# A transformer decoder block on eight cores: the list of units that all engines walk is laid anew

**Profile.** The page is one execution under the profiler, slowest core; times in us unless marked ns, Lnnn a source line. Parts: engine busy times, 40 slices in busy tenths (PEclk is TensorE's granted clock), DMA queues, the critical chain, the costliest instruction groups (busy, mean ns, idle before and its releaser), DMA issues.

```text
span 254.6 us, 4746 instructions; the slowest of 8 cores (252.8 to 255.3 us)
## 1 busy us (share of the span) xinstructions
PE 188.5 (74%) x1692; PEld 161.5 (63%) x1692; DVE 205.9 (81%) x437; ACT 104.5 (41%) x236; POOL 121.3 (48%) x125
## 2 busy tenths in 40 slices
PE   0049557576686999969999999999998797580703
PEld 0038353554475788969977889899988686460501
DVE  0499699999997999898889889656898686969581
ACT  3044373453184278652243744433531333332211
POOL 3234788668859867869541175134104226203000
PEclk9999965799998699995999999999999799866575
DMA  4996547884632028286410110200000000000001
GB/s 113 248 309 194 179 149 181 174 191 124 170 90 64 32 77 228 82 172 143 131 34 6 21 42 4 58 3 13 20 3 3 3 0 21 0 0 16 0 0 32
DMA packets 24416, 21.20 MB, mean 83 GB/s; under 512 B 16370, under 2 KB 20314, under 8 KB 24394
## 3 DMA queue, kind: packets, MB, share of 16 engines
q1 hardware_dynamic: 23850, 19.47, 29.0%
q0 software_dynamic: 544, 1.44, 2.2%
HBM read 15.88 MB, written 4.51 MB: 80 GB/s over the span
## 4 chain that ended last, share of the span: by engine, by line
DVE 44%; PE 33%; POOL 11%; issue 10%; ACT 2%; DVEq 0%; ACTq 0%; POOLq 0%
PE slot L519 7%; PE slot L590 7%; DVE rope L1209 5%; DVE rope L1210 4%; POOL rope_sums L1000 3%; DVE row_max_a L1225 3%; PE slot L743 2%; DVE split L365 2%; DVE wqk_lo L1119 2%; PE slot L571 2%; PE slot L543 2%; DVE ffn_rows L1079 2%; PE slot L563 2%; PE slot L601 2%; DVE ffn_rows L1133 1%
## 5 line engine op out<-in xcount | busy, mean ns | idle before, releaser
L519 PE MATMUL slot<-xT_hi,wqk_hi 128*128 128x200 f16 x80 | 23.5, 294 | 13.9 <-ACT rope L851 5.5
L590 PE MATMUL slot<-V,probs 100*100 100x68 f32 x256 | 27.8, 269 | 1.8 <-ACT probs L872 1.8
L590 PEld LDWEIGHTS slot<-V,probs 100*100 100x100 f32 x256 | 26.9, 184 | 2.7 <-issue 2.2
L1000 POOL TENSOR_TENSOR rope_sums<-rope 128x200 f32<-128x200 f32 x20 | 18.5, 923 | 16.8 <-DVE rope L1210 16.3
L970 POOL TENSOR_TENSOR ffn_rows<-ffn_rows 128x512 f32<-128x512 f32 (+2 forms) x8 | 11.6, 1450 | 27.1 <-DVE ffn_rows L1079 27.1
L519 PE MATMUL slot<-xT_lo,wqk_hi 128*128 128x200 f16 x80 | 23.5, 294 | 0.0
L519 PE MATMUL slot<-xT_hi,wqk_lo 128*128 128x200 f16 x80 | 23.4, 293 | 0.0
L1209 DVE TENSOR_TENSOR rope<-rope,cosT 128x400 f32<-128x400 f32 x20 | 16.7, 833 | 4.0 <-ACT rope L851 4.0
L519 PEld LDWEIGHTS slot<-xT_hi,wqk_hi 128*128 128x128 f16 x80 | 9.3, 117 | 16.1 <-ACT rope L851 6.1
L987 POOL TENSOR_TENSOR rstd<-var_eps,half 100x1 f32<-100x1 f32 (+1 forms) x10 | 7.4, 744 | 24.3 <-DVE var_eps L1158 24.3
L543 PE MATMUL slot<-maskM,idb 100*100 100x400 bf16 x48 | 16.9, 352 | 2.2 <-issue 2.2
(11 more groups left out here) (205 smaller groups left out, 609.4 us busy)
## 6 DMA issues: line engine op xcount, KB each, us to landing
rotated_qk<-split SPq DMA_DIRECT2D x20, 200.0 KB, 2.4
QA<-rotated_qk SPq DMA_DIRECT2D x32, 100.0 KB, 3.0
XK<-in_woT SPq DMA_DIRECT2D x8, 256.0 KB, 3.7
QA<-in_wqkT SPq DMA_DIRECT2D x6, 256.0 KB, 7.5
maskT_m<-in_maskT SPq DMA_DIRECT2D x2, 625.0 KB
XK<-in_wqkT SPq DMA_DIRECT2D x4, 256.0 KB, 7.9
KA<-rotated_qk SPq DMA_DIRECT2D x8, 100.0 KB, 2.8
ffn_rows<-in_w_down SPq DMA_DIRECT2D x2, 352.0 KB, 3.3
```

Source lines behind the costliest of these rows:

```text
L519: ins = pe.matmul(out, a(x), b(y), start=(first and i == 0), stop=(last and i == len(pairs) - 1))
L590: ins = pe.matmul(tile(at, *t)[0:T, n // 4, (n % 4) * W:(n % 4) * W + W], PR[kind][:, p, n * T:(n + 1) * T], v, start=True, stop=True)
L1000: pool.tensor_tensor(rsum[:, k, 0, :], abcos[:, k, 0, :], ab[:, k, 1, :], ALU.subtract)
```

**Old kernel.**

| | us |
|---|---|
| median of 3 runs | 259.13 (258.80 to 259.46) |
| profiled execution, span of the page's core | 254.6 |
| spans of the eight cores in that execution | 252.8 to 255.3 |
| VectorE busy on the page's core | 205.9 (81%) |
| TensorE matmul busy | 188.5 (74%) |
| GpSimd busy | 121.3 (48%) |
| ScalarE busy | 104.5 (41%) |

**Reference program.**

```python
x = x + _L0_attn_ref(_layernorm(x), qkv_w, qkv_b, out_w, out_b, sinks)
#   qkv = x @ qkv_w.T + qkv_b ; q, k = rope(q), rope(k)
#   logits = q.k / 8, masked ; w = exp(logits - m) / (sum + exp(sink - m)) ; (w @ v) @ out_w.T + out_b
x = x + _L0_xattn_ref(_layernorm(x), ctx_512, Wq, Wkv_expand, Wout)
#   q = x @ Wq.T ; k, v = split(ctx @ Wkv_expand.T) ; causal softmax attention ; @ Wout.T
x = x + _L0_ffn_ref(_layernorm(x), w_gate, w_up, w_down, up_reorder_index, down_reorder_index)
#   qx, sx, sc = quantise(x[:, up_idx])         # scale by row maximum, round to fp8
#   g, u = qlinear(qx, w_gate)[:, down_idx], qlinear(qx, w_up)[:, down_idx]   # weights rounded by row as well
#   t = silu(g) * u ; y = qlinear(quantise(t[:, down_idx]), w_down)
```

**Modification.**

`ORDER` holds the same 327 units in another sequence. No instruction, buffer or wait helper differs, but everything that is derived from positions does: each engine's program order, the slot that a unit takes, which earlier unit it waits for, and the order in which DMAs are issued. Parts of both lists (old ones first):

```diff
@@ -60,69 +60,69 @@
 ORDER = (
-    (0, ('wload', 1)), (0, ('load',)), (0, ('wload', 10)), (0, ('zero',)), (0, ('wload', 3)), (0, ('wload', 2)),
-    (0, ('wload', 0)), (0, ('ln', 1)), (0, ('wload', 7)), (0, ('wsplit', 1)), (0, ('wsplit', 10)), (0, ('nrm', 1)),
-    (0, ('wsplit', 2)), (0, ('wsplit', 3)), (0, ('wload', 11)), (0, ('wsplit', 0)), (0, ('wload', 5)), (0, ('xT', 1)),
-    (0, ('wsplit', 7)), (0, ('wload', 6)), (0, ('wload', 9)), (0, ('onehot',)), (0, ('wload', 4)), (0, ('qk', 0)),
-    (1, ('load',)), (0, ('wload', 8)), (0, ('qk', 1)), (0, ('later',)), (0, ('wsplit', 6)), (0, ('wsplit', 5)),
-    (0, ('wsplit', 4)), (0, ('split', 0)), (0, ('qk', 2)), (0, ('split', 1)), (0, ('qk', 3)), (0, ('wload', 16)),
-    (0, ('count', 'd')), (0, ('count', 'u')), (1, ('ln', 1)), (0, ('split', 2)), (0, ('qk', 4)), (0, ('split', 3)),
-    (0, ('kload',)), (0, ('qk', 5)), (0, ('wsplit', 9)), (0, ('wload', 13)), (0, ('mask rows', 0)),
...
-    (0, ('M', 'a', 0, 0)), (0, ('qload', 2)), (1, ('qk', 0)), (1, ('qk', 1)), (0, ('ctxT',)), (0, ('qload', 3)),
-    (0, ('M', 'a', 1, 2)), (1, ('split', 2)), (0, ('wsplit', 13)), (0, ('wload', 12)), (1, ('qk', 4)),
-    (1, ('split', 3)), (1, ('cload',)), (1, ('qk', 5)), (0, ('wsplit', 15)), (0, ('wsplit', 14)), (1, ('split', 4)),
-    (0, ('M', 'a', 1, 3)), (1, ('qk', 6)), (0, ('round rows', 1)), (0, ('S', 'a', 0, 0)), (0, ('S', 'a', 0, 1)),
-    (0, ('mT', 'a', 1, 0)), (0, ('V', 'a', 0, 0)), (0, ('wsplit', 12)), (0, ('V', 'a', 0, 1)), (0, ('mask rows', 2)),
-    (1, ('split', 5)), (1, ('qk', 7)), (0, ('S', 'a', 0, 2)), (0, ('OT', 'a', 0, 0)), (1, ('split', 6)),
-    (0, ('wsplit', 16)), (0, ('turn rows', 1)), (0, ('S', 'a', 0, 3)), (0, ('scale rows', 2)), (0, ('wload', 19)),
-    (0, ('V', 'a', 0, 2)), (0, ('wload', 18)), (0, ('round rows', 2)), (0, ('wload', 21)), (0, ('OT', 'a', 0, 1)),
-    (0, ('mask rows', 3)), (0, ('S', 'a', 1, 0)), (0, ('V', 'a', 0, 3)), (0, ('OT', 'a', 0, 2)),
...
-    (1, ('qk', 9)), (0, ('mask rows', 4)), (1, ('qload', 2)), (0, ('wsplit', 21)), (0, ('Y', 'a', 0, 0)),
-    (1, ('split', 8)), (0, ('wsplit', 20)), (0, ('OT', 'a', 1, 0)), (0, ('V', 'a', 1, 2)), (0, ('OT', 'a', 1, 1)),
-    (1, ('split', 9)), (0, ('V', 'a', 1, 3)), (0, ('OT', 'a', 1, 2)), (1, ('M', 'a', 1, 0)), (1, ('M', 'a', 0, 0)),
...
-    (0, ('tq', 0)), (1, ('S', 'c', 0, 1)), (1, ('M', 'c', 1, 0)), (1, ('M', 'c', 1, 1)), (1, ('V', 'c', 0, 1)),
-    (0, ('qT', 1)), (1, ('mT', 'c', 1, 0)), (0, ('tT', 0)), (0, ('G', 1)), (0, ('U', 1)), (1, ('OT', 'c', 0, 0)),
-    (0, ('D', 0)), (0, ('h', 1)), (1, ('Y', 'c', 0, 0)), (1, ('S', 'c', 1, 0)), (1, ('ln', 3, 0)), (0, ('hk', 1)),
-    (1, ('nrm', 3, 0)), (0, ('tq', 1)), (1, ('y', 0)), (1, ('V', 'c', 1, 0)), (1, ('S', 'c', 1, 1)),
-    (1, ('V', 'c', 1, 1)), (1, ('qT', 0)), (0, ('tT', 1)), (1, ('OT', 'c', 1, 0)), (1, ('G', 0)), (1, ('U', 0)),
-    (1, ('Y', 'c', 1, 0)), (1, ('h', 0)), (0, ('D', 1)), (1, ('ln', 3, 1)), (1, ('hk', 0)), (1, ('nrm', 3, 1)),
-    (1, ('tq', 0)), (1, ('y', 1)), (1, ('qT', 1)), (1, ('tT', 0)), (1, ('G', 1)), (1, ('U', 1)), (1, ('h', 1)),
-    (1, ('hk', 1)), (1, ('tq', 1)), (1, ('D', 0)), (1, ('tT', 1)), (1, ('D', 1)),
+    (0, ('wload', 1)), (0, ('load',)), (0, ('zero',)), (0, ('ln', 1)), (0, ('wsplit', 1)), (0, ('nrm', 1)),
+    (0, ('wload', 0)), (1, ('load',)), (0, ('wload', 11)), (0, ('wsplit', 0)), (1, ('ln', 1)), (0, ('xT', 1)),
+    (0, ('wload', 5)), (0, ('wload', 2)), (0, ('onehot',)), (0, ('wload', 3)), (0, ('wload', 10)), (0, ('qk', 0)),
+    (0, ('wload', 4)), (0, ('wsplit', 3)), (0, ('qk', 1)), (0, ('later',)), (0, ('wsplit', 10)), (0, ('split', 0)),
+    (0, ('wsplit', 2)), (0, ('count', 'd')), (0, ('wload', 6)), (1, ('nrm', 1)), (0, ('count', 'u')),
+    (0, ('wload', 16)), (0, ('wload', 8)), (0, ('wsplit', 11)), (0, ('qk', 2)), (0, ('split', 1)), (0, ('qk', 3)),
+    (0, ('wload', 7)), (0, ('wload', 9)), (0, ('wsplit', 4)), (0, ('wsplit', 5)), (0, ('wsplit', 6)), (0, ('v', 0)),
+    (0, ('split', 2)), (0, ('qk', 4)), (0, ('split', 3)), (0, ('kload',)), (0, ('wsplit', 7)), (0, ('qk', 5)),
...
+    (1, ('qk', 2)), (0, ('M', 'a', 0, 1)), (0, ('wload', 17)), (1, ('split', 1)), (0, ('wsplit', 13)), (1, ('qk', 3)),
+    (0, ('M', 'a', 1, 1)), (0, ('M', 'a', 0, 2)), (0, ('ctxT',)), (0, ('M', 'a', 0, 3)), (0, ('turn rows', 0)),
...
+    (0, ('S', 'a', 0, 0)), (0, ('S', 'a', 0, 1)), (0, ('V', 'a', 0, 0)), (0, ('S', 'a', 0, 2)),
+    (0, ('mT', 'a', 1, 0)), (1, ('split', 4)), (0, ('mask rows', 2)), (0, ('wload', 19)), (0, ('V', 'a', 0, 1)),
+    (0, ('OT', 'a', 0, 0)), (0, ('V', 'a', 0, 2)), (0, ('wsplit', 14)), (0, ('OT', 'a', 0, 1)), (0, ('wsplit', 15)),
+    (0, ('wsplit', 12)), (1, ('qk', 6)), (0, ('wload', 18)), (0, ('wload', 21)), (1, ('split', 5)),
+    (0, ('S', 'a', 0, 3)), (0, ('S', 'a', 1, 0)), (0, ('turn rows', 1)), (0, ('scale rows', 2)),
+    (0, ('round rows', 2)), (0, ('V', 'a', 0, 3)), (1, ('qload', 0)), (0, ('wload', 22)), (0, ('S', 'a', 1, 1)),
+    (1, ('qk', 7)), (1, ('qload', 1)), (0, ('OT', 'a', 0, 2)), (0, ('V', 'a', 1, 0)), (0, ('OT', 'a', 0, 3)),
+    (0, ('wload', 20)), (1, ('split', 6)), (0, ('wsplit', 17)), (0, ('wsplit', 19)), (0, ('V', 'a', 1, 1)),
+    (0, ('wsplit', 18)), (1, ('split', 7)), (0, ('mask rows', 3)), (0, ('S', 'a', 1, 2)), (0, ('turn rows', 2)),
+    (1, ('qk', 8)), (0, ('S', 'a', 1, 3)), (1, ('qk', 9)), (0, ('scale rows', 3)), (0, ('round rows', 3)),
+    (0, ('wsplit', 22)), (1, ('kload',)), (0, ('Y', 'a', 0, 0)), (0, ('OT', 'a', 1, 0)), (1, ('qload', 2)),
...
+    (0, ('tq', 0)), (1, ('S', 'c', 0, 1)), (1, ('M', 'c', 1, 0)), (0, ('qT', 1)), (1, ('M', 'c', 1, 1)),
+    (1, ('V', 'c', 0, 1)), (1, ('mT', 'c', 1, 0)), (0, ('tT', 0)), (0, ('G', 1)), (0, ('U', 1)),
+    (1, ('OT', 'c', 0, 0)), (0, ('h', 1)), (1, ('xv', 1)), (1, ('Y', 'c', 0, 0)), (1, ('ln', 3, 0)), (0, ('hk', 1)),
+    (0, ('D', 0)), (1, ('nrm', 3, 0)), (1, ('S', 'c', 1, 0)), (0, ('tq', 1)), (1, ('y', 0)), (1, ('V', 'c', 1, 0)),
+    (1, ('S', 'c', 1, 1)), (1, ('V', 'c', 1, 1)), (1, ('qT', 0)), (0, ('tT', 1)), (1, ('G', 0)), (1, ('U', 0)),
+    (1, ('OT', 'c', 1, 0)), (1, ('h', 0)), (1, ('Y', 'c', 1, 0)), (1, ('ln', 3, 1)), (0, ('D', 1)), (1, ('hk', 0)),
+    (1, ('nrm', 3, 1)), (1, ('tq', 0)), (1, ('y', 1)), (1, ('tT', 0)), (1, ('qT', 1)), (1, ('G', 1)), (1, ('U', 1)),
+    (1, ('h', 1)), (1, ('hk', 1)), (1, ('D', 0)), (1, ('tq', 1)), (1, ('tT', 1)), (1, ('D', 1)),
 )
```

More of the change, by code:

```diff
@@ L68 @@
-    (0, ('wsplit', 4)), (0, ('split', 0)), (0, ('qk', 2)), (0, ('split', 1)), (0, ('qk', 3)), (0, ('wload', 16)),
-    (0, ('count', 'd')), (0, ('count', 'u')), (1, ('ln', 1)), (0, ('split', 2)), (0, ('qk', 4)), (0, ('split', 3)),
-    (0, ('kload',)), (0, ('qk', 5)), (0, ('wsplit', 9)), (0, ('wload', 13)), (0, ('mask rows', 0)),
-    (0, ('wsplit', 11)), (0, ('split', 4)), (0, ('qk', 6)), (0, ('split', 5)), (0, ('qk', 7)), (0, ('wload', 17)),
-    (0, ('wsplit', 8)), (0, ('scale rows', 0)), (0, ('qload', 0)), (0, ('cload',)), (0, ('v', 1)), (1, ('nrm', 1)),
@@ L73 @@
-    (0, ('v', 0)), (0, ('split', 6)), (0, ('split', 7)), (0, ('wload', 15)), (0, ('qload', 1)), (0, ('qk', 8)),
-    (0, ('qk', 9)), (1, ('xT', 1)), (0, ('round rows', 0)), (0, ('split', 8)), (0, ('split', 9)),
[5 rows of a table removed]
-    (1, ('split', 3)), (1, ('cload',)), (1, ('qk', 5)), (0, ('wsplit', 15)), (0, ('wsplit', 14)), (1, ('split', 4)),
[3 rows of a table removed]
-    (0, ('wsplit', 16)), (0, ('turn rows', 1)), (0, ('S', 'a', 0, 3)), (0, ('scale rows', 2)), (0, ('wload', 19)),
[3 rows of a table removed]
-    (0, ('wsplit', 19)), (0, ('V', 'a', 1, 1)), (0, ('wload', 22)), (1, ('split', 7)), (0, ('wsplit', 18)),
@@ L89 @@
-    (0, ('S', 'a', 1, 2)), (1, ('qk', 8)), (0, ('turn rows', 2)), (0, ('S', 'a', 1, 3)), (0, ('scale rows', 3)),
-    (1, ('kload',)), (1, ('qload', 0)), (1, ('qload', 1)), (0, ('round rows', 3)), (0, ('wsplit', 22)),
-    (1, ('qk', 9)), (0, ('mask rows', 4)), (1, ('qload', 2)), (0, ('wsplit', 21)), (0, ('Y', 'a', 0, 0)),
[3 rows of a table removed]
-    (0, ('xk',)), (0, ('xzero',)), (0, ('scale rows', 4)), (1, ('M', 'a', 0, 2)), (0, ('nrm', 2, 0)),
-    (0, ('round rows', 4)), (0, ('Y', 'a', 1, 0)), (1, ('qload', 3)), (0, ('xkload',)), (0, ('xT', 2, 0)),
[29 rows of a table removed]
+    (0, ('wload', 1)), (0, ('load',)), (0, ('zero',)), (0, ('ln', 1)), (0, ('wsplit', 1)), (0, ('nrm', 1)),
@@ new lines @@
+    (0, ('wload', 7)), (0, ('wload', 9)), (0, ('wsplit', 4)), (0, ('wsplit', 5)), (0, ('wsplit', 6)), (0, ('v', 0)),
+    (0, ('split', 2)), (0, ('qk', 4)), (0, ('split', 3)), (0, ('kload',)), (0, ('wsplit', 7)), (0, ('qk', 5)),
+    (0, ('wsplit', 9)), (0, ('split', 4)), (0, ('qk', 6)), (0, ('v', 1)), (0, ('split', 5)), (0, ('wsplit', 8)),
+    (0, ('qk', 7)), (0, ('wsplit', 16)), (0, ('mask rows', 0)), (0, ('qload', 0)), (0, ('split', 6)),
+    (0, ('split', 7)), (0, ('qk', 8)), (0, ('qk', 9)), (1, ('xT', 1)), (0, ('scale rows', 0)), (0, ('M', 'a', 1, 0)),
@@ new lines @@
```

(9 more changed lines are left out.)

**Forecast.** VectorE was taken to bound the kernel up to 100 us, TensorE from 155 to 195, neither in the last 31. 259.1 - 1.0 - 0.8 - 0.1 = 257.2, put at 257.7 for new waits; 80% range 253.8 to 262.0 us.

**Outcome.** The kernel now needs 3.2% less time.

The new list takes 251.0 us (median of 4 runs, 250.43 to 251.20) against 259.0 for the old one: ratio 0.9678, 95% interval 0.9651 to 0.9705, so 8.3 us or 3.2% faster.

What follows compares the result with a forecast made beforehand.

Steps and rivals of the forecast that it cites:

- both saturated floors: VectorE up to 100 us (33.3 of 36, 47.3 of 50 us busy) and TensorE from 155 to 195 us (39.4 of 40) stay.
- The weight load of the output projection: Out-projection weight block, 6.33 us on the chain, issued late behind group 1's split 6; earlier issue gains 1.0 us.
- TensorE's early idle time: Pulling group 0's first V and OT units, v 0 and M units ahead of group 1's qk units gains 0.8 us.
- The strongest case against: Two narrow slots make engines block each other once per middle tile, delaying the full TensorE stretch: 261.5 us; slower given 0.30.
- The start: Fewer weight splits before group 0's first product, but they return right behind it on the same full engine: 0.
- The tail: Last feed-forward's sequence nearly the same; VectorE's 3.2 us of waits for G's and U's matmuls stay: 0 to minus 0.3.

**Why the prediction was wrong.**

The main cause of the 8 us is that VectorE's instructions are held up less by GpSimd, where that lies on the path to the end. Two results carry it. The first is a single meeting: a VectorE instruction of the second norm before the feed-forward, 0.47 us long, took 1.89 because a GpSimd product over 704 columns ran at the same time. With only that product turned into fills as long as it, which read no memory, the old list took 255.6 us instead of 258.8; with only this norm moved ahead of the product, as the new list has it, 255.2. So 2.7 to 3.5 us of the 8.3 are shown to come from one meeting of two instructions (by the intervals, from 1.1 to 5.5). By the mean of the eight cores the last VectorE instruction ends at 251.5 us in the old kernel's trace, at 248.9 with the fills and at 248.8 with the norm moved.

The second is that the new list's lead is gone once GpSimd's products no longer read memory. With all of them but the norms' power turned into fills the old list took 239.6 us and the new one 249.4: the old list gains 20.5 us by it, the new one 1.6, and the order of the two is reversed. That test is rougher, as the fills also keep GpSimd busy some 15 us less than the products did. With the same 437 instructions VectorE is busy 192.0 us in the new kernel instead of 205.9.

The list up to the first norm of the feed-forward, changed alone, took 257.0 us against 259.1; everything behind it, changed alone, 254.4. That is 2.0 and 4.6 us, 6.6 in sum against 8.3. The mean span of the eight cores fell by 1.0 and by 5.1 us in these two, and by 6.6 in the new kernel; the other 1.6 of its gain is that its slowest core stands 0.8 us above the mean instead of 2.3. That the 2.0 us of the first part come from fewer meetings is argued from its traces and not shown by a run.

- "No instruction goes away, so both saturated floors stay": this step failed, and with the tail's term below it put the measured time outside the range. I took VectorE's busy time, 33.3 of 36 us and 47.3 of 50 us in the two early stretches, for work. It was work and waiting in one: an instruction held up by GpSimd counts as busy. The page had the sign of it, since its group of 20 rope products had a mean of 833 ns, while the shortest of them took 554. With the fills in place of GpSimd's products VectorE was busy 181.5 us on core 2 of the old list instead of 205.6, and the kernel took 20.5 us less: under rows that I read as a floor lay 24 us of busy time that no instruction needed.
- The weight load of the output projection (6.33 us on the chain, 1.5 of wait, priced at 1.0 us): the mechanism was right, the wait is gone in the new kernel's trace. Its price was not measured by itself.
- TensorE's early idle time (priced at 0.8 us): the first part of the list, both terms together, was forecast to give 1.8 us and gave 2.0 alone. The size was met and the reason was not: on core 2 VectorE's stretch between 25 and 125 us fell by 5.9 us, and 4.6 came back as idle time (9.3 to 13.9 us), a trade that the forecast does not have. So that the sum was met here is luck. The strongest case against, new waits between the in-order engines, was real, and was paid for by the stretch; but its narrow PSUM slots are not what the trace shows, as in the new kernel 11.8 of the 13.9 us are waits for ScalarE and 2.1 for TensorE.
- The start (priced at 0): core 2's first rope product ends at 19.4 us instead of 22.0, but at the sixth of the 20 products the two lists are level again (38.8 us new, 38.4 old; by the mean of the eight cores 40.4 and 37.9). That step held: nothing of the early start was left.
- The tail (priced at 0 to minus 0.3 us): this term was the other failure, 4.6 us by the run with only this part changed. I compared the last feed-forward's units, which indeed run alike: from the last norm to the last output 19.8 us before and 19.7 after. The gain is made ahead of them, between 195 and 232 us, where I had not compared the sequence at all. It is the same mistake in small: one of the instructions there was mostly waiting. A late norm leaves TensorE idle for half of 5 us, and it then runs at a mean granted clock of 0.66; with the norm moved the clock stays at 1.00, on all eight cores.

Not settled: what gives the rest of the tail without that norm (256.7 us with only the later part changed, ratio 0.980 to 0.997, 1.8 us by the mean of the cores), and how much of it is again a meeting; how much of the first part's 2.0 us is TensorE's clock, whose mean on core 2 goes from 0.880 to 0.914 over the span; and why the new list is 10 us slower than the old one where both have fills. VectorE's busy time is the same in these two (181.5 and 182.3 us), so they differ in waits: in 100 us from 25 on VectorE is idle 10.7 us with the old list and 18 with the new. The ten small scalings, 0.15 us each at the shortest, last 11.7 us together with the new list and 4.8 with the old; whether they set off the waits was not tried.

**What to carry to other kernels.**

- Busy time of VectorE is not its work. Compare mean and shortest of each form; where they differ, look in the timeline for the GpSimd instruction beside the long ones, and count the excess as something that a new order can take away or add.
- Price a meeting by what waits behind it, not by its own length: with the first part of the list changed alone VectorE was busy 11.2 us less and the kernel gained 2.0, and 1.4 us of stretch in front of an idle TensorE was worth 2.7 to 3.5.
- When a whole order changes, join old and new at a point where both have done nearly the same units, and time the two halves, before explaining anything.
- One core of one execution is a poor witness: core 2's span fell by 8.1 us and the mean of the eight by 5.7. Take the mean of the cores for what a change gives, and the distance of the slowest from it as a second number.

**What the runs showed of the hardware.**

A VectorE instruction with two SBUF inputs was held up by GpSimd instructions that read SBUF and not by fills of nearly the same length: the rope product's median and longest were 638 and 2220 ns beside reading instructions, and 570 and 576 in the old list with fills, where 15 of the 20 products overlap one; the norm of 0.47 us took 1.89 beside a reading product and 0.48 beside a fill. The Trainium skill, "SBUF — State Buffer", section "Who interferes with whom", says that such an instruction contends with a GpSimd instruction that reads SBUF, "not with one that only writes it"; by that rule the traces agree. Of instructions in a mode with both ports the section says that whoever issues first gets the shared pair for the whole instruction and the other blocks. Our norm is a case of two inputs and looks the same: it started at 194.47 us and ended at 196.36, 0.28 us after the GpSimd product (194.41 to 196.08).

I had not expected that a fill could hold up one-input instructions for so long. In the new kernel a 128x2 scaling of 0.15 us stands beside GpSimd's 2.76 us fill of the cross-attention keys:

```profile
119.83 2.76 POOL L938 MEMSET XK<- 128x3200 f32 x1
```
```profile
120.79 1.82 DVE L1069 TENSOR_SCALAR wr<-wr 128x2 f32<-128x2 f32 x1
```

The same section counts `tensor_scalar` among the instructions that can enter a mode with both ports, when their operands meet its conditions, and can then contend with GpSimd, which is how these rows look. And GpSimd pays too: its rope sums of 0.59 us at the shortest took up to 3.17 us in the old kernel.
